# Column-strip norms for the attention bounds, and a re-cut of the opening loads of x, in an eight-core attention and feed-forward kernel

**Trace summary.** The page is one execution under the profiler, slowest core; times in us unless marked ns, Lnnn a source line. Parts: engine busy times, 40 slices in busy tenths (PEclk is TensorE's granted clock), DMA queues, the critical chain, the costliest instruction groups (busy, mean ns, idle before and its releaser), DMA issues.

```text
span 1901.9 us, 30209 instructions; the slowest of 8 cores (1898.6 to 1901.9 us)
## 1 busy us (share of the span) xinstructions
PE 1861.0 (98%) x11432; PEld 946.6 (50%) x11432; DVE 694.2 (36%) x1483; ACT 694.6 (37%) x1027; POOL 135.7 (7%) x266
## 2 busy tenths in 40 slices
PE   6999999999999999999999999999999999999997
PEld 2344455555555555555544444444565444444454
DVE  0497744444444444444410111110763122221167
ACT  2453565666666656565610111110572000000034
POOL 1110100000000000000010000000011000000000
PEclk9999999999999999999999999999999999999998
DMA  9985172222222222322274444443587545444326
GB/s 149 171 139 98 18 117 45 45 45 45 45 45 46 45 46 48 52 46 45 34 146 74 77 77 78 78 78 78 179 184 119 89 79 83 74 81 79 61 111 244
DMA packets 46220, 161.50 MB, mean 85 GB/s; under 512 B 5248, under 2 KB 7424, under 8 KB 46080
## 3 DMA queue, kind: packets, MB, share of 16 engines
q0 software_dynamic: 36576, 125.91, 40.2%
q1 hardware_dynamic: 9504, 33.66, 5.0%
HBM read 268.66 MB, written 16.78 MB: 150 GB/s over the span
## 4 chain that ended last, share of the span: by engine, by line
PE 95%; DMA 3%; issue 1%; DVE 1%; ACT 0%; DVEq 0%; POOL 0%; ACTq 0%; POOLq 0%
PE ps L728 46%; PE ps L424 23%; PE ps L620 7%; PE ps L580 6%; PE ps L248 5%; DMA XO<-xt 3%; PE ps L642 1%; PE ps L453 1%; PE ps L889 1%; PE ps L825 1%; PE ps L933 1%; PE ps L504 1%; PE ps L1042 1%; PE ps L517 1%; PE ps L739 1%
## 5 line engine op out<-in xcount | busy, mean ns | idle before, releaser
L424 PE MATMUL ps<-XO,RING 128*128 128x512 bf16 x2048 | 540.2, 379 | 0.0
L593 ACT ACTIVATE PRB<-ps,ST 128x512 bf16<-128x512 f32 (+2 forms) x640 | 411.1, 644 | 276.5 <-PE ps L580 270.6
L728 PE MATMUL ps<-RING,X3T 128*128 128x512 bf16 x2048 | 457.0, 379 | 0.0
L728 PE MATMUL ps<-RING,AT 128*128 128x512 bf16 x1992 | 434.2, 379 | 0.0
L728 PEld LDWEIGHTS ps<-RING,X3T 128*128 128x128 bf16 x2048 | 198.9, 98 | 233.4
L728 PEld LDWEIGHTS ps<-RING,AT 128*128 128x128 bf16 x1992 | 193.8, 98 | 228.9
L424 PEld LDWEIGHTS ps<-XO,RING 128*128 128x128 bf16 x2048 | 193.9, 98 | 156.9 <-issue 1.0
L620 PEld LDWEIGHTS ps<-KV,PRB 128*128 128x128 bf16 x2304 | 183.3, 98 | 149.8 <-issue 0.6
L620 PE MATMUL ps<-KV,PRB 128*128 128x129 bf16 x2304 | 235.9, 221 | 0.2 <-DVE PRB L604 0.2
L580 PE MATMUL ps<-QT,KV 128*128 128x512 bf16 (+3 forms) x768 | 229.3, 326 | 0.4 <-DVE ST L462 0.4
L758 DVE BATCH_NORM_STATS2 BN<-AU 128x6 f32<-128x512 bf16 x64 | 44.4, 694 | 343.6 <-ACT AU L755 343.6
(11 more groups left out here) (133 smaller groups left out, 1222.5 us busy)
## 6 DMA issues: line engine op xcount, KB each, us to landing
RING<-wq POOLq DMA_DIRECT2D x64, 512.0 KB, 5.2
RING<-wo POOLq DMA_DIRECT2D x64, 512.0 KB, 5.2
RING<-wb POOLq DMA_DIRECT2D x64, 512.0 KB, 5.2
out<-OUT SPq DMA_DIRECT2D x17, 512.0 KB, 3.0
XO<-xt POOLq DMA_DIRECT2D x16, 512.0 KB, 12.0
XT<-xt POOLq DMA_DIRECT2D x16, 512.0 KB, 11.8
STG<-xq SPq DMA_DIRECT2D x16, 512.0 KB, 5.3
XQR<-xq SPq DMA_DIRECT2D x16, 512.0 KB, 5.1
```

What stands on the lines that cost most here:

```text
L424: tok = self.PE.do(lambda e: e.matmul(out=self.bk(banks[half]), lhsT=self.RING[:, col:col + 128], rhs=self.XO[:, 16384 * half + 512 * ic:1 ...
L593: self.exp_tok[J] = ACT.do(lambda e: e.activation(out=self.PRB[:, pb:pb + tot], in_=self.bk(J % 2, 0, tot), func=AF.Exp, bias=self.st(24 + ...
L728: ins = e.matmul(out=self.bk(b), lhsT=A[:, a:a + 128], rhs=self.RING[:, off + 512 * c:off + 512 * (c + 1)], start=(start and c == 0), stop ...
```

**Old kernel.**

| What | Value |
|---|---|
| time of the profiled execution | 1903.47 us |
| its span, slowest core | 1901.9 us |
| TensorE busy over the span | 1861.0 us, 98% |
| ScalarE, VectorE busy | 694.6 us, 694.2 us |
| chain of waits: TensorE, DMA | 95%, 3% |
| 400 to 600 us (attention): TensorE, ScalarE, VectorE busy of 200 us | 199.74, 122.46, 84.50; granted clock 1.00 |
| 0 to 20 us: TensorE busy, DMA share | 7.32 us, 0.85 |
| 20 to 40 us: TensorE busy, DMA share, granted clock | 15.02 us, 1.04, 0.96 |
| 60 to 80 us: TensorE busy, DMA share | 20.00 us, 1.04 |
| idle time of TensorE ahead of the first group's latent matmuls, all for x | 21.7 us, of it 12.42 before the first |
| norms: 96 matmuls; 96 maxima on VectorE | 379 ns a matmul from start to end; 66.1 us |

**Task.**

```python
y = layernorm(x)
q = y @ Wq.T                          # 32 heads of 128
lat = y @ [Wk_down, Wv_down].T        # 512 latent columns, 8 key heads
k, v = k_cmp @ Wk_up.T, v_cmp @ Wv_up.T
a = softmax(causal(q @ k.T / sqrt(128))) @ v
x = x + layernorm(a @ Wo.T)
h = layernorm(x)
out = x + layernorm(h @ W_base.T + b + top2_experts(h))
```

**Change tried.** The first part packs the norms. Up to four squares (two of q, and in 14 heads two of k as well) are written to four slots, and four matmuls of 32 output partitions put their norms into the four strips of one bank. One maximum over 128 partitions follows. Its column is multiplied by a mask into a 128x4 bf16 tile, and a matmul with ones puts the four maxima on all partitions (`largest`). This happens once for each of heads 1 to 30, at fixed steps, and twice in `up`. The second part is in phase A: up to eight load requests are outstanding instead of four, and the last x unit of the first group is loaded as four pieces with a semaphore each, on which the matmuls of a piece wait.

```diff
--- before.py
+++ after.py
@@ -127,6 +127,7 @@
         self.TMP = at("TMP", 2048, F32, M)
         self.QT = at("QT", 3072, BF16, M)
         self.QSQ = at("QSQ", 1024, BF16, M + 6144)
+        self.QSK = at("QSK", 1024, BF16, M + 14336)
         self.RSTD = at("RSTD", 1024, F32, M + 8192)
         self.MEAN = at("MEAN", 512, F32, M + 12288)
         self.RSO = at("RSO", 512, F32, M + 14336)
@@ -154,6 +155,7 @@
             Queue(sem(n)) for n in ("s_pe", "s_act", "s_dve", "s_pool", "s_sp"))
         self.ring_sem = [sem(f"s_ring{i}") for i in range(NSLOT)]
         self.x_sem = [sem(f"s_x{i}") for i in range(32)]
+        self.piece_sem = [sem(f"s_piece{i}") for i in range(4)]
         self.wku_sem, self.cst_sem, self.wra_sem = sem("s_wku"), sem("s_cst"), sem("s_wra")
         self.bt_sem = [sem(f"s_bt{i}") for i in range(2)]
         self.xq_sem = [sem(f"s_own{i}") for i in range(8)]
@@ -203,13 +205,16 @@
         self.ones_f = DVE.do(lambda e: e.memset(self.ONF[:], 1.0))
         DVE.do(lambda e: e.memset(self.st(0), EPS))
         self.eps = DVE.do(lambda e: e.memset(self.st(1), 1.0))
+        clear = DVE.do(lambda e: e.memset(self.st(8, 4), 0.0))
+        for i in range(4):
+            self.masks = DVE.do(lambda e, i=i: e.memset(self.ST[32 * i:32 * i + 32, 8 + i:9 + i], 1.0 / 32), clear)
 
     def phase_a(self):
         PE, ACT, DVE, POOL, SP = self.PE, self.ACT, self.DVE, self.POOL, self.SP
-        wkv_tok, x_tok, issued = [], {}, []
+        wkv_tok, x_tok, issued, piece = [], {}, [], {}
 
         def pace():
-            return issued[-4] if len(issued) >= 4 else None
+            return issued[-8] if len(issued) >= 8 else None
 
         def load_wkv(q):
             wkv_tok.append(POOL.dma(
@@ -223,6 +228,14 @@
 
         def load_x(s, q):
             t, off = x_place(s, q)
+            if (s, q) == (0, 7):
+                for i in range(4):
+                    piece[i] = POOL.dma(lambda e, i=i: e.dma_start(out=t[:, off + 512 * i:off + 512 * (i + 1)],
+                                                                   in_=self.xt_h[7][:, 512 * i:512 * (i + 1)]),
+                                        self.piece_sem[i], pace() if i == 0 else None)
+                x_tok[s, q] = piece[3]
+                issued.append(piece[3])
+                return
             x_tok[s, q] = POOL.dma(lambda e: e.dma_start(out=t[:, off:off + 2048], in_=self.xt_h[8 * s + q]),
                                    self.x_sem[8 * s + q], pace())
             issued.append(x_tok[s, q])
@@ -238,7 +251,8 @@
             n = 8 * s + q
             half = 2048 * (n % 2)
             sq_tok[n] = ACT.do(lambda e: e.activation(out=self.SQ[:, half:half + 2048], in_=t[:, off:off + 2048],
-                                                      func=AF.Square), x_tok[s, q], sq_used.get(n - 2))
+                                                      func=AF.Square), x_tok[s, q], sq_used.get(n - 2),
+                                *(piece.values() if n == 7 else ()))
 
         def kv_unit(s, q):
             t, off = x_place(s, q)
@@ -248,7 +262,7 @@
                 tok = PE.do(lambda e, i=i, fc=fc: e.matmul(
                     out=self.bk(fc), lhsT=self.RING[:, 2048 * q + 512 * i + 128 * fc:2048 * q + 512 * i + 128 * fc + 128],
                     rhs=t[:, off + 512 * i:off + 512 * (i + 1)], start=(q == 0 and i == 0), stop=(q == 7 and i == 3)),
-                    wkv_tok[q], x_tok[s, q], *(self.free[fc] if q == 0 and i == 0 else ()), tell=(n == 15))
+                    wkv_tok[q], piece[i] if (s, q) == (0, 7) else x_tok[s, q], *(self.free[fc] if q == 0 and i == 0 else ()), tell=(n == 15))
             kv_tok[s, q] = tok
 
         def strip(b, i):
@@ -439,33 +453,48 @@
             self.free[banks[half]] = (ev,)
             self.q_ev[h, half] = ev
 
-    def square(self, src, *after):
-
-        sl = self.qsq_n % 2
-        self.qsq_n += 1
-        tok = self.ACT.do(lambda e: e.activation(out=self.QSQ[:, 512 * sl:512 * (sl + 1)], in_=src, func=AF.Square),
-                          self.qsq_used[sl], self.lat, *after)
-        return sl, tok
-
-    def norm(self, sq, b, col):
-
-        sl, sq_tok = sq
-        tok = self.PE.do(lambda e: e.matmul(out=self.bk(b), lhsT=self.ONE[:], rhs=self.QSQ[:, 512 * sl:512 * (sl + 1)],
-                                            start=True, stop=True), sq_tok, *self.free[b])
-        self.qsq_used[sl] = tok
-        got = self.DVE.do(lambda e: e.reduce_max(out=self.st(col), in_=self.bk(b), axis=AX.X), tok, self.bound_done)
+    def sq_place(self, slot):
+        return (self.QSQ if slot < 2 else self.QSK)[:, 512 * (slot % 2):512 * (slot % 2) + 512]
+
+    def square(self, slot, src, *after):
+
+        self.sq_tok[slot] = self.ACT.do(lambda e: e.activation(out=self.sq_place(slot), in_=src, func=AF.Square),
+                                        self.qsq_used[slot], self.lat, *after)
+
+    def norms(self, n, b):
+
+        PE, DVE = self.PE, self.DVE
+        ps, off = self.PP[b // 2], 512 * (b % 2)
+        for i in range(n):
+            tok = PE.do(lambda e, i=i: e.matmul(out=ps[32 * i:32 * i + 32, off:off + 512], lhsT=self.ONE[:, 0:32],
+                                                rhs=self.sq_place(i), start=True, stop=True),
+                        self.sq_tok[i], *self.free[b], tell=(i == n - 1))
+        for i in range(n):
+            self.qsq_used[i] = tok
+        got = DVE.do(lambda e: e.reduce_max(out=self.ST[0:32 * n, 22:23], in_=ps[0:32 * n, off:off + 512], axis=AX.X),
+                     tok, self.diag)
+        self.free[b] = (got,)
+        self.diag = DVE.do(lambda e: e.tensor_tensor(out=self.ST[:, 12:14].bitcast(BF16), in0=AP(self.ST, 22, [[208, 128], [0, 4]]),
+                                                     in1=self.st(8, 4), op=ALU.mult), got, self.masks, self.diag_used)
+
+    def largest(self, b, q_col, k_col=None):
+
+        PE, DVE = self.PE, self.DVE
+        tok = self.diag_used = PE.do(lambda e: e.matmul(out=self.bk(b, 0, 4), lhsT=self.ONE[:], rhs=self.ST[:, 12:14].bitcast(BF16),
+                                                        start=True, stop=True), self.diag, *self.free[b])
+        got = DVE.do(lambda e: e.reduce_max(out=self.st(q_col), in_=self.bk(b, 0, 2), axis=AX.X), tok, self.bound_done)
+        if k_col is not None:
+            got = DVE.do(lambda e: e.reduce_max(out=self.st(k_col), in_=self.bk(b, 2, 2), axis=AX.X), tok, self.kmax)
         self.free[b] = (got,)
         return got
 
     def key_max(self, g, tok):
-        c = 8 + 4 * (g % 2)
-        self.kmax = self.DVE.do(lambda e: e.reduce_max(out=self.st(20 + g % 2), in_=self.st(c, 4), axis=AX.X), tok)
-
-    def bound(self, h, tok):
-
-        q, b = 200 + 2 * (h % 3), 24 + h % 3
-        a = self.DVE.do(lambda e: e.scalar_tensor_tensor(out=self.st(28), in0=self.st(q), scalar=self.st(q + 1),
-                                                         in1=self.st(20 + (h // 4) % 2), op0=ALU.max, op1=ALU.mult),
+        self.kmax = self.DVE.do(lambda e: e.tensor_tensor(out=self.st(20 + g % 2), in0=self.st(14), in1=self.st(15), op=ALU.max), tok)
+
+    def bound(self, h, q_col, tok):
+
+        b = 24 + h % 3
+        a = self.DVE.do(lambda e: e.tensor_tensor(out=self.st(28), in0=self.st(q_col), in1=self.st(20 + (h // 4) % 2), op=ALU.mult),
                         tok, self.kmax, self.bound_done)
         a = self.DVE.do(lambda e: e.tensor_scalar(out=self.ST[:, 29:30].bitcast(I32), in0=self.ST[:, 28:29].bitcast(I32),
                                                   scalar1=0.5, scalar2=float(0x1FBD1DF5), op0=ALU.mult, op1=ALU.add), a)
@@ -527,21 +556,21 @@
         for g in range(8):
             for pr in range(4):
                 key_tile(g, pr)
-        rounds = [("q", 0, 0), ("q", 0, 1), ("q", 1, 0), ("q", 1, 1), ("k", 0, 0), ("k", 0, 1), ("k", 0, 2), ("k", 0, 3)]
-        pend = {}
         for kc in range(16):
-            if kc in pend:
-                kind, n, r, sq = pend[kc]
-                tok = self.norm(sq, 4 + kc % 2, 200 + 2 * n + r if kind == "q" else 8 + r)
-            if 1 <= kc <= 8:
-                kind, n, r = rounds[kc - 1]
-                pend[kc + 2] = (kind, n, r, self.square(self.q_src(n, r), self.q_ev[n, r]) if kind == "q"
-                                else self.square(self.k_src(n, r), self.k_tok[n, r]))
+            n, r = kc // 4, kc % 4
+            if n < 2 and r < 2:
+                self.square(r, self.q_src(n, r), self.q_ev[n, r])
+            elif n < 2:
+                self.square(r, self.k_src(0, 2 * n + r - 2), self.k_tok[0, 2 * n + r - 2])
             for vh in range(2):
                 end = value_tile(kc, vh)
-        self.key_max(0, tok)
-        self.bound(0, self.kmax)
-        self.bound(1, self.kmax)
+            if kc in (4, 8):
+                self.norms(4, 4 + kc // 8)
+            if kc in (6, 10):
+                got = self.largest(4 + kc // 10, 16 + kc // 10, 14 + kc // 10)
+        self.key_max(0, got)
```

(34 more changed lines are left out.)

**Estimate beforehand.** TensorE was taken to bound the kernel at both places, with loads bounding the opening until about 60 us. From 1902.5 us, 3 for the norms and 2.5 for the opening came off: 1897 us, range 1889 to 1903.

**Outcome.** The kernel needs nearly the same time, 0.34% less.

The kernel after the change takes 1895.71 us (median of 8 runs, lowest 1895.15) where the kernel before takes 1902.36 us beside it (lowest 1901.73). The ratio is 0.9966, with a 95% interval of 0.9956 to 0.9976: 6.65 us less by the medians, 6.58 by the lowest times, well clear of the spread.

The account below looks back on a forecast made before the run.

Parts of the forecast that it names:

- The cost of changing shape: TensorE, both places: going from full-width matmuls to strips and back costs 0.27 us, read from 4.11 us per phase A unit.
- a lone group: TensorE: one packed group of strips among full-width matmuls costs about 0.48 us; 32 cost 15.4 us.
- The gain by the norms: TensorE: 96 norms of about 21 us, less 15.4 for packed groups and 2.2 for small matmuls, save about 3 us.
- the small matmuls: TensorE, after each packed group: 32 four-column matmuls, a weight load and little more, at 0.07 us each, together 2.2 us.
- The opening: Start of phase A: eight requests give at most 1 us, four pieces some 2 us; together 2.5 us.
- The way to a slower kernel: Attention: packed squares delay exponents in 14 heads, the maximum chain holds TensorE 0.5 us in 30 heads: 15 us, 1912 us.

**Why the prediction was right, and where its terms were off.**

**The main cause.** Most of the gain is TensorE time of the norms. In the attention TensorE has hardly a gap (199.74 of 200 us busy), so 88 full-width matmuls of 0.216 us, 19.0 us, were replaced by 30 groups of strips at 0.42 to 0.43 us and 30 small matmuls at 0.02 to 0.03 us, about 13.6 us. That makes 5.4 us; the attention got about 5.1 us shorter on all eight cores (725.6 to 720.5; TensorE's waits in it grew by 0.4 us, from 2.9 to 3.3), and the stage ahead of it, with the last 8 norms, 0.8 us. With the packed norms alone the kernel took 1895.96 us, ratio 0.9965 to the kernel before; the whole change has 0.9966. With the norms packed in the same way but by full-width matmuls, it took 1903.41 us, ratio 1.0004: it is the strips side by side that save, not the grouping, the fewer maxima or the fewer waits.

**The cost of changing shape: right, and it decided the size.** The prediction took from a phase where strips alternate with full-width matmuls that going in and out costs 0.27 us, so that a lone group costs 0.48 us instead of 0.21. Replacing each norm of the kernel before by four strips of its own, with the same arithmetic, took 1922.69 us instead of 1902.94, and the attention grew by 19.2 to 19.3 us for 88 norms: 0.22 us a change. The 0.27 us was what is left of the 4.11 us of a whole unit of phase A when 0.213 us are taken off for each of 16 full-width matmuls and two strip groups. But a full-width matmul takes 0.216 us from start to start: the 16 latent matmuls of an undisturbed unit in the kernel before took 3.45 us, from 57.48 to 60.93. With that the same 4.11 us leave 0.23, what the attention shows to within 0.01 us. Without this cost the packing would have saved 30 times 0.22 us more, over 6 us, in the attention alone. The Trainium skill says in "TensorEngine Tiling (Array Packing)", section "Key Properties", that changing the tiling mode drains TensorE. The traces agree with it as far as they go: 0.22 us for going in and out, and weight loads that no longer run ahead.

**The gain by the norms: right mechanism, sized too low.** The prediction had 3 us, from 21 less 15.4 for 32 groups less 2.2 for the small matmuls, which is 3.4 before rounding. The measured gain is 5.9 us. The groups cost 0.43 us and not 0.48, which is 1.6 us over 32 of them, and a small matmul 0.02 to 0.03 us and not 0.07, which is 1.3 to 1.6 us: its weights are loaded under the matmul before it (the load at 442.75 us, the scores matmul from 442.75, the small one from 442.96). Of these 6.3 to 6.6 us, 0.4 went to longer waits of TensorE in the attention.

The Trainium skill, in "TensorEngine Tiling (Array Packing)", section "Instruction Overhead", gives each matmul an overhead of about 60 cycles, so that one with a single column takes as long as one with 60; at the granted 2.4 GHz that is an estimate of 0.025 us for the small matmul, and the 0.02 to 0.03 us of the traces agree.

**The opening: sized too high.** The prediction gave the pieces and the longer queue 2.5 us. The opening alone gave 1901.45 us, ratio 0.9996 (0.9986 to 1.0006), not to be told from nothing; over six executions of kernels with either opening the first group ended 0.7 us sooner in the mean of the cores. The prediction let the matmuls of the last unit start some 2 us before the unit has wholly landed, and carried all of it to the sum. They do start that early (2.1 us on core 3). The step that failed is that the landing was taken to stay where it was: the last unit was wholly there 1.3 us later, in the mean of the cores on which its load was waited for, so its matmuls started only 0.85 us sooner. On 4 of 16 cores a wait of 0.26 to 1.14 us for the next unit's load took more of the lead. The DMA engines were full before and after (share 1.04 and 1.05 between 20 and 60 us, core 0), and the median time from the issue of such a load to its landing went from 12.0 us to 25.4 with eight requests outstanding. Whether the longer queue or the four issues for one unit moved the landing is open.

**The sum.** 1897 us was forecast and 1895.7 measured: one term was 2.9 us too small, and the other, by the 0.7 us above, 1.8 us too large. The two errors cancelled in part: that the total came out within 1.3 us is luck to that extent, though the mechanism of the larger term is shown.

**The way to a slower kernel** was that squares bunched on ScalarE and the chain of maximum, mask and matmul would hold TensorE up in each head. It did not come about: in the attention TensorE waited 2.9 us in all before and 3.3 us after, in both kernels nearly all of it ahead of a transposing matmul and none of it ahead of a norm. Only in the stage before the attention did TensorE once wait 0.5 us for a square.

**What to carry to other kernels.**

Narrow matmuls in strips pay only by the group: at full clock a visit to the strip shape costs 0.43 us where a full-width 128x512 matmul costs 0.216, so two matmuls packed into one visit break even and four save half. Gather strips until the visit is paid for, or put them beside strips that are there anyway. When a load is cut so that its first part can be used sooner, compare when its first part and its last land with when the whole landed before: here, behind full DMA engines, the last part came 1.3 us later, and of 2.1 us of lead 0.85 was left.

**What the runs showed of the hardware.**

A group of two strips costs TensorE the same as a group of four. The timeline of TensorE in the kernel after has both; here is a head with two.

```profile
509.20 0.38 PE L610 MATMUL ps<-QT,KV 128*128 128x512 bf16 x1
509.51 0.39 PE L469 MATMUL ps<-QSQ,ONE 128*32 128x512 bf16 x2
509.84 0.82 PE L438 MATMUL ps<-XO,RING 128*128 128x512 bf16 x3
```

It is 0.64 us from the first row to the last. Around a group of four it is the same, from the scores matmul at 440.24 to the q matmul at 440.88. A visit costs as much as two full-width norms, so the 16 groups of two in this kernel give next to nothing, and the 14 groups of four in the attention give nearly all of it: 14 times 0.43 us is 6.0, less 0.65 for the small matmuls: 5.4 us against the measured 5.1 (the waits took 0.4).

The slowest core of the opening is a matter of the clock. In the kernel before, three cores ran the last unit of the first group in 5.30 us and the others in 3.61; those three, at 67.0 to 67.5 us, were the latest to end the first group. The windows of two of them, cores 5 and 7, over that unit show it (window, its length, busy time and count of TensorE, weight loads, VectorE, ScalarE and GpSimd, granted clock, DMA share, GB/s).

```profile
57.00:63.00 6.00, 5.33 (x24) 2.18 (x25) 0.00 (x0) 1.91 (x1) 1.05 (x2) 0.72 1.05 168
57.00:63.00 6.00, 5.58 (x32) 2.47 (x32) 0.00 (x0) 2.09 (x2) 1.05 (x2) 0.72 1.03 170
```

The granted clock was 0.72 there, of 1.00 on cores 0 and 3, after TensorE had waited 2.54 us for a load on core 5: part of the stretch ran at the lower of the two levels, 1.2 GHz. Which core and which unit it hits changes from execution to execution: with the same opening, the packed norms alone had it on no core in this unit, and their slowest core ended the first group at 65.0 us in place of 67.5. That is more than the opening's change is worth.
